# Attention in one transformer block on one core: TensorE's strips in seven visits a group of heads, maxima turned in two halves, query and key tiles by halves

## The chip, the cores and the metric

One core of one Trainium2 chip runs the whole kernel. The metric is the device time of one execution in microseconds (us), as a median of several runs. Everything is computed in float32 (some operands are split into a high and a low part so that TensorE's products keep float32 accuracy).

## The reference

The kernel computes a transformer block whose layer norms are modulated by a condition `c`. There are 4 batches of 1024 positions, a model width of 512, 16 heads of 32 elements, and a gated feed-forward layer of inner width 2048:

```python
mod = (silu(c) @ wmod).reshape(4, 6, 1, -1)
sa, ca, ga, sb, cb, gb = (mod[:, n] for n in range(6))
h = layernorm(x) * (1 + ca) + sa
q, k, v = split_heads(h @ Wq.T), split_heads(h @ Wk.T), split_heads(h @ Wv.T)
q, k = rope(q), rope(k)
scores = where(causal, q @ k.T / sqrt(32), -inf)
x = x + ga * ((softmax(scores) @ v) @ Wo.T)
h = layernorm(x) * (1 + cb) + sb
gate, up = split(h @ w_gate_up.T)
x = x + gb * ((silu(gate) * up) @ w_down.T)
```

(`ga` and `gb` are kept at least 0.25 away from zero.) The change is in the softmax and its products, and in how queries and keys are laid out for them.

## The kernel before

Four stages follow each other. `project` makes queries, keys and values of all heads and stores them in DRAM (`q_d`, `k_d`, `v_d`); `attend` computes the attention; `merge` multiplies by `Wo` and prepares the second layer norm; the last stage is the feed-forward layer. The change touches the end of `project`, the helper class that carries the maxima (its instance is `top`), and `attend`.

`attend` handles 16 groups, one after another: 4 batches with 4 groups of 4 heads (`HG`). Batches 1 and 2 run in a hardware loop, batches 0 and 3 are written out. A group has 12 steps (`NS`): step s takes one chunk `c` of 512 queries (2 chunks) and one block `j` of 128 keys, chunk 0 with 4 blocks and chunk 1 with 8. For each step and each of the four heads TensorE makes a transposed score (L891, out of 98 rows: 96 rows of split query and key terms, and two rows with ones in the key tile and the negated row maximum, high and low part, in the query tile, so that the product comes out with the maximum already taken off). ScalarE turns it into exponentials (L1048, `probs`, four buffers). GpSimd zeroes what lies above the diagonal (L1090, steps 0 to 3 and 8 to 11, whose products are narrower from step to step: 512, 384, 256 and 128 queries). TensorE then makes two things in strips of 32 columns of its array, one strip a head, all four heads side by side: the context by the values (`values`, L907) and the softmax sums by a tile of ones (`sums`, L923). To save some of the sums, the exponentials of steps 4, 5 and 6 (`POOLED`) are added up on GpSimd (L1111) and those of steps 9 and 10 (`LATE`) are added to that on VectorE (L980); the pooled result is summed in one step at the group's end.

Between these, TensorE makes the untransposed scores of the *following* group for its row maxima: 38 units of one or several products (L116) with a mask product on the diagonal (L122), in three banks of PSUM (`score`), each read by a maximum on VectorE (L131). After the last unit, VectorE merges two partial maxima (L146), TensorE turns them (L137), and VectorE negates them into a high and a low row (L149, L151). SP then stores them into the following group's query tile (L158). The first transposed scores of the following group wait for that store (`m_stored`, L888 and the wait ahead of it).

The order on TensorE comes from a planner that runs at build time: in each step it puts two heads' scores, the values of the step before, two more heads' scores, and the sums of the step before if it has any; units go where the planner's costs and a pace of 780 say that a bank is free.

SP issues, in this order, for a group: the context store of the group before's second chunk, the maxima's store for the following group, then (after the last strips of this group) the staging of the next batch's tiles into this group's place, and the context store of the first chunk. Staging is twelve DMAs of 256 KB (L169, 16 partitions each, four runs of 4 KB a partition) and one of V (L828, 512 KB). In the last batch, loads for `merge` take its place. All of these are on SP's one hardware queue. Before the first group, SP stages groups 2 and 3 of the first batch.

Of the kernel before, what the change touches and what calls it, by code (L numbers as in the profile page):

```python
# [24 lines left out]
P = 128  # L25
# [37 lines left out]
class RowMaxima:  # L63
# [7 lines left out]
    NU = len(UNITS) + 1  # L71
    assert NU % CR_UNIT == 0

    def __init__(self, nc, ctx):
# [10 lines left out]
        self.q, self.k = sb("q", [P, HG, S], F32R), sb("k", [P, HG, S], F32R)  # L85
# [3 lines left out]
        self.maxima = sb("maxima", [P, HG, self.QT])  # L89
        self.first = sb("first", [P, HG, self.QT // 2])  # L90
        self.m_hi, self.m_lo = sb("hi", [HG * self.QT, P], F32R), sb("lo", [HG * self.QT, P], F32R)
# [4 lines left out]
        operands = [self.ROWS + 2, HG, S]  # L96
# [10 lines left out]
    def products(self, pe, b, g, n, score, q, k):  # L107

        nc = self.nc
        first, heads, t, e, keys = self.UNITS[n]  # L110
        banks = score.shape[1]
        slot = n % banks
        pe.wait_ge(self.unit_read, (b * NG + g) * self.NU + n + 1 + self.CR_UNIT - banks)
        for i in range(heads):
            at = i * keys
            last = nc.tensor.matmul(score[:, slot, at:at + keys], q[0:self.ROWS, first + i, t * P:(t + 1) * P],  # L116
                                    k[0:self.ROWS, first + i, e * TILE:e * TILE + keys], start=i == 0, stop=True,
                                    skip_group_check=i > 0)
# [6 lines left out]
    def reduce(self, dve, b, g, n, score):  # L125

        i, heads, t, e, keys = self.UNITS[n]
        to = self.maxima[:, i:i + heads, t] if self.diagonal(t, e) else self.first[:, i:i + heads, t - self.QT // 2]
        dve.wait_ge(self.unit_done, (b * NG + g) * self.NU + n + 1)
        scored = score[:, n % score.shape[1], 0:heads * keys].rearrange("p (i k) -> p i k", k=keys)  # L130
        self.nc.vector.reduce_max(to, scored, AX.X).then_inc(self.unit_read, 1)  # L131

    def turn(self, pe, b, g, score):

        gg, n = b * NG + g, len(self.UNITS)
        pe.wait_ge(self.merged, gg + 1)
        self.nc.tensor.transpose(score[0:HG * self.QT, n % score.shape[1], 0:P],  # L137
                                 self.maxima[:].rearrange("p i t -> p (i t)"), self.ident[:]).then_inc(self.unit_done, 1)

    def negate(self, dve, b, g, score):  # L140

        nc, gg, n = self.nc, b * NG + g, len(self.UNITS)
# [1866 lines left out]
```

## Time and profile before

| what | us |
|---|---|
| median of 3 runs | 2170.19 |
| lowest and highest of them | 2167.07, 2180.64 |
| the profiled execution, its own time | 2173.55 |
| its span in the trace | 2171.8 |
| groups 0 and 1: first scores at | 360.62, 419.17 |
| groups 2, 13 and 15: first scores at | 463.81, 899.22, 977.68 |
| `merge`: first product at | 1013.66 |

The attention takes 653 of the 2171.8 us of the span. The difference between an execution's time and its span lies around the span. The mean granted clock of TensorE over the span is 0.97 of full speed.

### The profile page before, as it was taken

What the parts mean: (1) busy time and instruction counts of PE and PEld (TensorE: products, weight loads), DVE (VectorE), ACT (ScalarE), POOL (GpSimd) and SP (SyncE); (2) the same over time, 40 slices, a digit from 0 to 9 for tenths busy, and PEclk for the clock granted to TensorE, in tenths of its full rate; (3) what the DMA queues carried; (4) which work ended last, traced back from release to release, by engine and by line L of the source; (5) the groups of instructions that cost most, each with busy time, mean ns of one, the idle gap of its engine ahead of it and who ended that gap; (6) DMA issues with size and microseconds to landing.
All of it is one profiled execution on the core that took longest, in us unless ns stands there. A gap on an engine that the chain in (4) does not pass through costs nothing. (4 is left out here: it accounts for less than half of the span.)

```text
span 2171.8 us, 32012 instructions
## 1 busy us (share of the span) xinstructions
PE 2026.6 (93%) x10676; PEld 1480.3 (68%) x10676; DVE 1284.9 (59%) x1963; ACT 904.0 (42%) x1706; POOL 1070.4 (49%) x759
## 2 busy tenths in 40 slices
PE   6999986699999999999886999999999999999998
PEld 5888864355554555554765887878887887878876
DVE  7675654577777777774886555545554555445532
ACT  2222212355555565564113444345442454334522
POOL 4565542244443343445675455554375545654434
PEclk9999997899999999999998999999999999999999
DMA  7545549876776786612772212322123211422113
GB/s 280 194 167 193 141 150 170 123 113 103 109 111 102 111 111 101 117 50 79 239 273 97 73 49 73 112 75 67 54 88 107 77 52 52 133 68 73 39 39 107
DMA packets 178891, 242.83 MB, mean 112 GB/s; under 512 B 10256, under 2 KB 101680, under 8 KB 177712
## 3 DMA queue, kind: packets, MB, share of 16 engines
q1 hardware_dynamic: 172304, 231.37, 44.3%
q10 hardware_dynamic: 6432, 9.47, 1.3%
q8 instruction: 87, 1.43, 0.3%
q14 instruction: 68, 0.56, 0.1%
HBM read 164.77 MB, written 75.51 MB: 111 GB/s over the span
## 5 line engine op out<-in xcount | busy, mean ns | idle before, releaser
L1048 ACT ACTIVATE attend_probs<-attend_trans 128x512 f32<-128x512 f32 (+3 forms) x768 | 336.3, 493 | 287.2 <-PE attend_trans L891 284.2
L131 DVE TENSOR_REDUCE top_maxima<-attend_score 128x1 f32<-128x384 f32 (+3 forms) x330 | 196.6, 633 | 110.1 <-PE attend_score L122 110.0
L1090 POOL TENSOR_SCALAR_AFFINE_SELECT attend_probs<-attend_probs 128x512 f32<-128x512 f32 x128 | 81.5, 637 | 297.5 <-ACT attend_probs L1048 297.5
L131 DVE TENSOR_REDUCE top_first<-attend_score 128x1 f32<-128x512 f32 x240 | 155.4, 685 | 34.4 <-PE attend_score L116 33.9
L907 PE MATMUL attend_acc<-attend_probs,attend_vs 128*32 128x512 f32 (+3 forms) x1536 | 164.3, 500 | 1.1 <-POOL attend_probs L1090 0.7
L1642 PE MATMUL mlp_banks<-feed_rows_h,feed_w1h 128*128 128x512 f32 x448 | 141.3, 397 | 18.3 <-ACT mlp_hidden L1651 13.9
L1642 PE MATMUL mlp_banks<-feed_rows_h,feed_w0h 128*128 128x512 f32 x448 | 141.1, 397 | 14.8 <-issue 10.9
L1547 POOL TENSOR_TENSOR feed_w0l<-mlp_sums,feed_w0h 128x768 fp32r<-128x768 f32 (+1 forms) x62 | 80.1, 1292 | 132.1 <-ACT feed_w0h L1541 132.1
L1547 POOL TENSOR_TENSOR feed_w1l<-mlp_sums,feed_w1h 128x768 fp32r<-128x768 f32 (+1 forms) x62 | 80.2, 1293 | 131.4 <-ACT feed_w1h L1541 131.4
L1642 PE MATMUL mlp_banks<-feed_rows_l,feed_w1h 128*128 128x512 f32 x448 | 140.3, 395 | 0.0
L1642 PE MATMUL mlp_banks<-feed_rows_h,feed_w1l 128*128 128x512 f32 x448 | 140.2, 394 | 0.0
L1642 PE MATMUL mlp_banks<-feed_rows_l,feed_w0h 128*128 128x512 f32 x448 | 139.9, 394 | 0.0
L1642 PE MATMUL mlp_banks<-feed_rows_h,feed_w0l 128*128 128x512 f32 x448 | 139.6, 393 | 0.0
L1863 DVE TENSOR_TENSOR mlp_third<-mlp_banks,mlp_third 128x512 f32<-128x512 f32 x64 | 44.3, 692 | 156.3 <-ACT mlp_third L1651 156.3
L1791 ACT ACTIVATE mlp_hidden<-mlp_hidden 128x512 f32<-128x512 f32 x64 | 40.6, 634 | 221.6 <-DVE mlp_hidden L1859 221.6
L1111 POOL TENSOR_TENSOR top_v_out<-attend_probs 128x2048 f32<-128x2048 f32 x16 | 73.5, 4594 | 95.0 <-ACT attend_probs L1048 95.0
L1923 POOL TENSOR_TENSOR mlp_wd1l<-mlp_wd_raw,mlp_wd1h 128x512 fp32r<-128x512 f32 x32 | 59.7, 1864 | 110.0 <-ACT mlp_wd1h L1819 110.0
L1642 PEld LDWEIGHTS mlp_banks<-feed_rows_h,feed_w1h 128*128 128x128 f32 x448 | 84.6, 191 | 38.1 <-issue 16.4
L1766 PE MATMUL mlp_banks<-mlp_wd1h,mlp_hid1h 128*128 128x512 f32 x256 | 102.1, 399 | 8.8 <-POOL mlp_wd1l L1923 8.8
L1642 PEld LDWEIGHTS mlp_banks<-feed_rows_h,feed_w0h 128*128 128x128 f32 x448 | 86.0, 193 | 33.6 <-issue 15.4
L451 POOL TENSOR_TENSOR project_r_lo<-project_r,project_r_hi 128x1024 fp32r<-128x1024 f32 x32 | 77.0, 2405 | 51.1 <-ACT project_r_hi L493 51.1
L1766 PE MATMUL mlp_banks<-mlp_wd1l,mlp_hid1h 128*128 128x512 f32 x256 | 101.7, 397 | 0.0
(224 smaller groups left out, 5092.3 us busy)
## 6 DMA issues: line engine op xcount, KB each, us to landing
feed_raw<-w_guT SPq DMA_DIRECT2D x62, 512.0 KB, 4.4
mlp_wd_raw<-w_downT SPq DMA_DIRECT2D x64, 256.0 KB, 2.7
project_xt<-x SPq DMA_DIRECT2D x8, 1024.0 KB, 6.2
q_hi<-project_r_hi SPq DMA_DIRECT2D x16, 512.0 KB, 2.8
q_lo<-project_r_lo SPq DMA_DIRECT2D x16, 512.0 KB, 3.7
k_hi<-project_r_hi SPq DMA_DIRECT2D x16, 512.0 KB, 2.8
k_lo<-project_r_lo SPq DMA_DIRECT2D x16, 512.0 KB, 3.7
v<-top_v_out SPq DMA_DIRECT2D x32, 256.0 KB, 3.8
```

The lines of the kernel that those rows point to most:

```text
L131: self.nc.vector.reduce_max(to, scored, AX.X).then_inc(self.unit_read, 1)
L451: nc.gpsimd.tensor_tensor(r_lo[n % 2][:], r[n % 2][:], raw(r_hi[n % 2][:]), ALU.subtract).then_inc(r_lo_done, 1)
L907: last = nc.tensor.matmul(acc[i * DK:(i + 1) * DK, 0, off:], vs[g][:, j, i * DK:(i + 1) * DK], probs[s % BUFS][:, i, off:], start=j == 0, ...
L1048: nc.scalar.activation(probs[s % BUFS][:, i, off:], trans[:, (s * HG + i) % RING, off:], ACT.Exp, scale=SCALE).then_inc(exp_done, 1)
L1090: nc.gpsimd.affine_select(block_, block_, [[0, HG], [1, P]], ALU.is_ge, 0.0, base=0, channel_multiplier=-1).then_inc(masked, 1)
L1111: nc.gpsimd.tensor_tensor(total[:], so_far[:], probs[s % BUFS][:], ALU.add).then_inc(added, 1)
L1547: self.nc.gpsimd.tensor_tensor(lo, source, raw(hi), ALU.subtract).then_inc(self.w_lo_done, 1)
L1642: last = self.nc.tensor.matmul(banks[:, j % 2 * 3 + bank], self.w[j % 2][ws][:, w_at, k], self.rows[hs][:, rows_at, k], start=which in (1, ...
L1766: last = nc.tensor.matmul(banks[:, s], hid_s[j % 2][hs][:, s // SUB, s % SUB * P:(s % SUB + 1) * P], wd[j % 2][ws][:], start=j == 0 and on ...
L1791: nc.scalar.activation(hidden[:, j, 0], hidden[:, j, 0], ACT.Silu).then_inc(silu1_done, 1)
L1863: nc.vector.tensor_tensor(third[:, j % 2], banks[:, j % 2 * 3 + 2], third[:, j % 2], ALU.add).then_inc(up2, 1)
L1923: nc.gpsimd.tensor_tensor(wd[j % 2][1][:], wd_raw[j % 2][:], raw(wd[j % 2][0][:]), ALU.subtract).then_inc(wd_lo_done, 1)
```

## The change

On TensorE, the planner is gone. A table `VISITS` says after which step the strips run and for which steps, values and sums together: seven visits a group, the last of them (steps 10 and 11, with the pooled sum) after step 0 of the following group. A second table, `ITEMS`, says how many maxima items stand ahead of each head's scores. The sequence has 40 items: units 0 to 13, a turn of the first half of the queries, the other units, a turn of the second half. The last five items (`TAIL`) run in the steps 0 and 1 of the group that they belong to. Each half is negated and stored by itself; the first half is waited for at step 0, the second at step 4, where the second chunk begins. Query and key tiles are laid out half by half (`[P, 2, HG, TILE]`), and `q_d` and `k_d` have one row of 16 KB for each partition of a group's term; the weights of queries and keys and the rotary tables are permuted to match on the host, and `project` stores each result with twice as many DMAs. The late adds go from VectorE to GpSimd. ScalarE evacuates the second chunk's accumulators after step 1 of the following group. SP's order changes with all that.

```diff
-        self.q, self.k = sb("q", [P, HG, S], F32R), sb("k", [P, HG, S], F32R)
+        self.q, self.k = sb("q", [P, 2, HG, TILE], F32R), sb("k", [P, 2, HG, TILE], F32R)
...
+    SEQUENCE = [*range(14), "first", *range(14, len(UNITS)), "second"]
+    TURN = [SEQUENCE.index("first"), SEQUENCE.index("second")]
...
+    def bank_free(self, pe, b, g, at, banks):
+        before = next(n for n in range(at - 1, -self.NU - 1, -1) if n % self.NU % banks == at % banks)
+        pe.wait_ge(self.unit_read, (b * NG + g) * self.NU + before + 1 + self.CR_UNIT)
...
 def stage_terms(sp, b, g, q, k, q_d, k_d, staged):
-                sp.dma_start(raw(dst[at:at + HALF]), rows[b, g // 2, g % 2, a]).then_inc(staged, DMA)
+                sp.dma_start(raw(dst[at:at + HALF]).rearrange("f u i s -> f (u i s)"), rows[b, g // 2, g % 2, a]).then_inc(staged, DMA)
...
-                    to = dst[part].rearrange("(b g a p) (u s) -> b u g p a s", b=B, g=2, a=2, u=2)
-                    sp.dma_start(to[i, u, n % 2], raw(src[:])).then_inc(r_stored[n % 2], DMA)
+                    to = dst[part].rearrange("(b g a x) (u i s) -> b u g a x i s", b=B, g=2, a=2, u=2, i=HG)
+                    for a in range(2):
+                        sp.dma_start(to[i, u, n % 2, a], raw(src[:, a])).then_inc(r_stored[n % 2], DMA)
...
-    ORDER = (0, 1, HG, 2, 3, HG + 1)
-    PACE = 780
+    VISITS = {2: (0, 1), 4: (2, 3), 6: (4, 5), 7: (6,), 8: (7,), 10: (8, 9), 0: (10, 11)}
+    SUMMED = [s for s in range(NS) if s not in POOLED and s not in LATE]
+    ITEMS = (
+        (0, 1, 0, 3), (1, 1, 0, 2), (0, 1, 0, 1), (1, 1, 1, 1), (1, 1, 1, 1), (3, 0, 0, 1),
+        (0, 1, 1, 1), (1, 1, 1, 1), (1, 1, 1, 1), (0, 0, 1, 1), (1, 1, 0, 0), (0, 1, 1, 1),
+    )
+    TAIL = 5
...
             def group(b, g, first, last):
                 following = (b, g + 1) if g + 1 < NG else (b + 1, 0)
                 if not (first and g == 0):
-                    store(*before(b, g), 1)
+                    top.store(sp, b, g, 1, qs[g])
+                    sp.wait_ge(pv_done, (b * NG + g) * NS + CR_PV)
+                    sp.sem_inc(group_seen, 1)
+                    if g == 0:
+                        stage(b, NG - 1)
+                    elif not last:
+                        stage(b + 1, g - 1)
+                    else:
+                        load_for_merge(g - 1)
+                    for c in range(CH):
+                        store(*before(b, g), c)
                 if not (last and g == NG - 1):
-                    top.store(sp, *following, qs[following[1]])
-                if not last:
-                    sp.wait_ge(pv_done, ((b * NG + g) + 1) * NS + CR_PV)
-                    stage(b + 1, g)
...
-                store(b, g, 0)
+                    top.store(sp, *following, 0, qs[following[1]])
...
                 if s == 0 and i == 0:
-                    pe.wait_ge(top.m_stored, (gg + 2) * 2 * DMA)
+                    pe.wait_ge(top.m_stored, (2 * gg + 2) * 2 * DMA)
+                if s == LAST[0] + 1 and i == 0:
+                    pe.wait_ge(top.m_stored, (2 * gg + 3) * 2 * DMA)
...
+            def visit(b, g, steps):
+                for s in steps:
+                    values(b, g, s)
+                    if s == NS - 1:
+                        sums(b, g, None)
+                    if s in SUMMED:
+                        sums(b, g, s)
...
+                    if s == 1 and not (first and g == 0):
+                        evacuate(*before(b, g), 1)
...
                     if s in DIAG:
                         mask(b, g, s)
+                    if s - 1 in LATE:
+                        add_late(b, g, s - 1)
```

The order on TensorE, in the first group (group 0), before: the end of step 2 and the beginning of step 3. L923 are the sums of step 0, L907 with 384 columns the values of step 1, L891 scores, L116 and L122 maxima units of the following group.

```order
258 L116 MATMUL attend_score<-second_k,second_q 128x384
259 L122 MATMUL attend_score<-top_mask_r,top_ident_r 128x128
260 L923 MATMUL attend_acc<-attend_probs,attend_ones 32x512 x4
261 L116 MATMUL attend_score<-second_k,second_q 128x512
262 L122 MATMUL attend_score<-top_mask_r,top_ident_r 128x128
263 L116 MATMUL attend_score<-second_k,second_q 128x512
264 L122 MATMUL attend_score<-top_mask_r,top_ident_r 128x128
265 L891 MATMUL attend_trans<-top_q,top_k 128x128 x2
266 L116 MATMUL attend_score<-second_k,second_q 128x512
267 L122 MATMUL attend_score<-top_mask_r,top_ident_r 128x128
268 L907 MATMUL attend_acc<-attend_probs,attend_vs 32x384 x4
```

In the changed kernel, at the end of step 2 of the same group (scores are L907 there, values L923, sums L939, units L122 and L128):

```order
253 L122 MATMUL attend_score<-second_k,second_q 128x384
254 L128 MATMUL attend_score<-top_mask_r,top_ident_r 128x128
255 L907 MATMUL attend_trans<-top_q,top_k 128x128
256 L923 MATMUL attend_acc<-attend_probs,attend_vs 32x512 x4
257 L939 MATMUL attend_acc<-attend_probs,attend_ones 32x512 x4
258 L923 MATMUL attend_acc<-attend_probs,attend_vs 32x384 x4
259 L939 MATMUL attend_acc<-attend_probs,attend_ones 32x384 x4
260 L122 MATMUL attend_score<-second_k,second_q 128x384
261 L128 MATMUL attend_score<-top_mask_r,top_ident_r 128x128
```

The values and sums of steps 0 and 1, four parts with full-array products between them before, now stand behind one another.

The order on SP, before, from the maxima's store for a following group (L158) on: the store goes out first, and the staging waits for the last strips of the group in progress (`pv_done`).

```order
185 L158 DMA third_q<-top_hi 1x32x128 [waits top_unit_read]
186 L158 DMA third_q<-top_lo 1x32x128
187 L846 ISA
188 L169 ISA [waits attend_pv_done]
189 L169 DMA second_q<-q_hi 16x4x1024
190 L169 ISA
191 L169 DMA second_q<-q_hi 16x4x1024 x3
192 L169 DMA second_q<-q_lo 16x4x1024 x2
193 L169 DMA second_k<-k_hi 16x4x1024 x2
194 L169 DMA second_k<-k_lo 16x4x1024 x2
195 L169 DMA second_k<-k_hi 16x4x1024 x2
```

In the changed kernel, from the end of a staging (L196) on; L170 is the store of the first half for the following group:

```order
212 L196 DMA top_k<-k_hi 16x4096 x2
213 L837 DMA attend_vs<-v 128x8x128
214 L845 ISA
215 L847 REGISTER_ALU [waits attend_cn_done]
216 L847 DMA ctx<-attend_cn 128x512
217 L845 REGISTER_ALU
218 L847 ISA [waits attend_cn_done]
219 L847 DMA ctx<-attend_cn 128x512
220 L167 ISA
221 L170 DMA third_q<-top_hi 1x16x128 [waits top_unit_read]
222 L170 DMA third_q<-top_lo 1x16x128
```

The store for which a group's first scores wait has moved behind the staging and both context stores on the same queue; the second half's store stands ahead of the next staging.

## Rows read from the trace of the kernel before

**Rows 1.** The page: busy time of the engines; costliest groups, one row (exponentials).

```profile
PE 2026.6 (93%) x10676; PEld 1480.3 (68%) x10676; DVE 1284.9 (59%) x1963; ACT 904.0 (42%) x1706; POOL 1070.4 (49%) x759
...
L1048 ACT ACTIVATE attend_probs<-attend_trans 128x512 f32<-128x512 f32 (+3 forms) x768 | 336.3, 493 | 287.2 <-PE attend_trans L891 284.2
```

**Rows 2.** Windows: length, busy us of PE, PEld, DVE, ACT, POOL (count), clock, DMA.

```profile
419.20:463.80 44.60, 42.62 (x279) 21.93 (x280) 31.19 (x50) 22.46 (x50) 14.89 (x10) 0.93 0.69 96
463.80:899.20 435.40, 431.74 (x3071) 233.75 (x3071) 323.39 (x540) 251.41 (x572) 184.54 (x132) 1.00 0.75 108
899.20:977.70 78.50, 78.50 (x561) 42.50 (x560) 58.84 (x99) 49.21 (x111) 33.55 (x24) 1.00 0.20 69
977.70:1013.70 36.00, 32.37 (x243) 11.94 (x242) 12.62 (x15) 25.87 (x61) 21.46 (x14) 1.00 0.21 74
```

**Rows 3.** Timeline of PE, steps 5 and 6 of a group: start, us, instruction.

```profile
610.00 0.40 PE L116 MATMUL attend_score<-third_k,third_q 96*128 96x512 f32 x1
610.25 0.40 PE L891 MATMUL attend_trans<-second_q,second_k 98*128 98x512 f32 x1
610.58 1.06 PE L907 MATMUL attend_acc<-attend_probs,attend_vs 128*32 128x512 f32 x8
611.57 0.74 PE L116 MATMUL attend_score<-third_k,third_q 96*128 96x512 f32 x2
612.15 0.40 PE L891 MATMUL attend_trans<-second_q,second_k 98*128 98x512 f32 x1
...
612.68 0.45 PE L891 MATMUL attend_trans<-second_q,second_k 98*128 98x512 f32 x1
```

**Rows 4.** Timeline of PE, end of the same group and start of the next.

```profile
616.94 0.28 PE L137 MATMUL attend_score<-top_ident,top_maxima 128*32 128x128 f32 x1
...
623.61 1.04 PE L923 MATMUL attend_acc<-top_v_out,attend_ones 128*32 128x512 f32 x8
624.47 0.40 PE L923 MATMUL attend_acc<-attend_probs,attend_ones 128*32 128x128 f32 x8
624.80 0.44 PE L891 MATMUL attend_trans<-third_q,third_k 98*128 98x384 f32 x1
```

**Rows 5.** Timeline of VectorE, the two negations of that group.

```profile
617.36 0.28 DVE L149 TENSOR_SCALAR top_hi<-attend_score 32x128 fp32r<-32x128 f32 x1 [0.81 <-PE attend_score L137]
617.67 0.28 DVE L151 SCALAR_TENSOR_TENSOR top_lo<-attend_score,top_hi 32x128 fp32r<-32x128 f32 x1
```

**Rows 6.** Timeline of SP's issues: at the start, and behind the group of rows 4.

```profile
399.39 9.11 SPq L158 DMA_DIRECT2D second_q<-top_hi  x1
...
625.07 1.84 SPq L169 DMA_DIRECT2D second_q<-q_hi  x4
...
657.25 0.53 SPq L158 DMA_DIRECT2D attend_qs<-top_hi  x1
```

**Rows 7.** The maxima's store (L158) from 470 to 978 us: issue to landing.

```profile
DMA to landing us min/median/max: 2.1/2.2/3.4
```

**Rows 8.** DMA rate, 40 slices of 1 us from 585, from 624 and from 784.

```profile
GB/s 0 61 233 139 152 139 139 172 127 156 131 172 135 139 148 131 176 131 152 135 164 139 130 116 258 332 288 31 8 0 0 0 0 16 16 16 8 0 0 0
...
GB/s 0 0 193 148 147 107 156 98 143 115 131 131 123 131 123 131 119 143 119 147 102 156 107 156 107 136 92 218 320 396 51 0 0 0 16 16 0 0 16 0
...
GB/s 0 0 160 168 131 127 111 123 98 131 127 131 107 131 94 131 123 111 127 98 143 111 143 102 139 102 139 86 110 261 335 318 10 6 16 16 0 0 0 16
```

**Rows 9.** Windows at the end of group 0 and behind it, columns as in rows 2.

```profile
402.60:419.20 16.60, 0.29 (x3) 0.15 (x2) 2.03 (x4) 0.45 (x2) 1.90 (x2) 0.57 0.96 148
420.00:430.00 10.00, 10.00 (x69) 5.49 (x69) 3.37 (x6) 5.47 (x12) 1.27 (x2) 0.74 0.41 58
```

**Rows 10.** Timeline of all engines in the last group: GpSimd's pooled add and mask, VectorE's late add.

```profile
998.77 4.59 POOL L1111 TENSOR_TENSOR top_v_out<-top_v_out,attend_probs 128x2048 f32<-128x2048 f32 x1
...
1007.81 0.64 POOL L1090 TENSOR_SCALAR_AFFINE_SELECT attend_probs<-attend_probs 128x512 f32<-128x512 f32 x1 [2.07 <-ACT attend_probs L1048]
...
1008.55 1.23 DVE L980 TENSOR_TENSOR top_v_out<-top_v_out,attend_probs 128x1024 f32<-128x1024 f32 x1 [0.95 <-POOL attend_probs L1090]
```

More of the change, by code:

```diff
@@ new lines, in turn, with merge_halves @@
+    def turn(self, pe, b, g, half, score):
+        gg, at = b * NG + g, self.TURN[half]
+        self.bank_free(pe, b, g, at, score.shape[1])
+        if half:
+            pe.wait_ge(self.merged, gg + 1)
+        self.nc.tensor.transpose(score[0:HG * self.QT // 2, at % score.shape[1], 0:P],
+                                 self.maxima[:, half].rearrange("p i t -> p (i t)"), self.ident[:]).then_inc(self.unit_done, 1)
+    def merge_halves(self, dve, b, g):
+        dve.wait_ge(self.unit_read, (b * NG + g) * self.NU + self.TURN[1] + self.CR_UNIT)
+        self.nc.vector.tensor_tensor(self.maxima[:, 1], self.maxima[:, 1], self.first[:], ALU.max).then_inc(self.merged, 1)
@@ L162, in stage_terms, with item, read @@
+    def item(self, pe, b, g, at, score, q, k):
+        if at in self.TURN:
+            self.turn(pe, b, g, self.TURN.index(at), score)
+        else:
+            self.products(pe, b, g, at, score, q, k)
+    def read(self, dve, b, g, at, score):
+        if at in self.TURN:
+            if at == self.TURN[1]:
+                self.merge_halves(dve, b, g)
+            self.negate(dve, b, g, self.TURN.index(at), score)
+        else:
+            self.reduce(dve, b, g, at, score)
 def stage_terms(sp, b, g, q, k, q_d, k_d, staged):
@@ L422, in _ @@
             tile(NT // 2 - 1, 1, last=True)
-            for m in range(4 * UNITS_PAIR, len(top.UNITS)):
-                top.reduce(dve, 0, 0, m, turned)
-            top.negate(dve, 0, 0, turned)
+            for at in range(4 * UNITS_PAIR, top.NU):
+                top.read(dve, 0, 0, at, turned)
         @block.gpsimd
@@ L872, in _ @@
             batches(sp, group)
-            store(B - 1, NG - 1, 1)
+            for c in range(CH):
+                store(B - 1, NG - 1, c)
             sp.wait_ge(x_in, 2 * DMA)
@@ L943, in group @@
                             scores(*following, 0, part)
-                        if not final:
-                            for n in SLOTS[s * PARTS + at]:
-                                if n == 0:
-                                    pe.wait_ge(staged[following[1]], (following[0] + (following[1] > 0)) * STAGE)
-                                top.products(pe, *following, n, score, qs[following[1]], ks[following[1]])
-                            if s * PARTS + at == TURN_AT:
-                                top.turn(pe, *following, score)
-                values(b, g, NS - 1)
-                for n in SUMS[NS]:
-                    sums(b, g, n)
+                    if s == 0 and not (first and g == 0):
+                        visit(*before(b, g), VISITS[0])
+                    elif s in VISITS and s > 0:
+                        visit(b, g, VISITS[s])
             for i in range(HG):
```

215 lines of the change are left out of this document (94 added, 121 removed).

## The prediction

> **What bounds the kernel now.** I read the engine table first: TensorE (PE) is busy for 93% of the span [rows 1]. That average mixes four stages, so the second view was the table of stretches over the attention's sixteen head groups, cut at the first transposed-scores product of a group [rows 2]. In the eleven groups from 463.8 to 899.2 us PE is busy 431.74 of 435.40 us: a group costs 435.4/11 = 39.58 us, of which PE works 39.25; VectorE is busy 29.4 and GpSimd 16.8 in each. 899.2 to 977.7 gives two more groups at 39.25, with PE busy throughout. PE's own stream is the bound there. Three groups differ. The first ends in 16.6 us in which PE did 0.29 us of work, and right behind them the granted clock is 0.74 [rows 9]; the second takes 44.6 us; the last has no maxima of a following group beside it and takes 36.0.
>
> Third, the order in time on PE, for what a visit to the strips costs. A product over the full array has a pitch of 0.24 us (610.00 to 610.25), but 0.33 when strips follow (610.25 to 610.58); a strip step of 512 columns alone takes 0.99 (610.58 to 611.57); and two full products behind it take 0.58 instead of 0.48 [rows 3]. Inside a visit of three steps a 512-column step takes 0.86 (623.61 to 624.47) [rows 4]. So one visit costs 0.09 + 0.13 + 0.10 = 0.32 us beside its streaming.
>
> Fourth, SP and its transfers. Each group's staging of the next batch's query and key tiles (twelve DMAs of 256 KB, then V and two context stores) goes out just behind the last strips (624.80 to 625.07) and the rows of the maxima 32 us later, at 657.25 [rows 4, 6]. In slices of 1 us the queue works for 27 of them at its shortest, 29 in the group just named, 30 at its longest, most of it at only 90 to 170 GB/s [rows 8]. So the rows meet an empty queue and land in 2.2 us (median) [rows 7].
>
> **The change part by part.** *Visits.* A group of before has 18 (eleven of values alone, six of sums alone, one of three steps at its end; the named twenty are steps). Seven remain: 11 × 0.32 = 3.5 us less per group. The strips' columns are the same.
>
> The Trainium skill, "TensorE: Matmul & The Clock Gate", Part 3, The mechanism, says that weight loads overlap products in flight only when their row group differs; strips here share all rows, so by that rule each step would keep its own exposed load and joining would save less (without the 0.10, 0.22 a visit, 2.4 us a group). The 0.86 us for 512 columns inside a visit, beside 0.99 alone, speaks against it.
>
> *What PE gets in addition.* A second transpose of the maxima: 0.1. Item 0 of the next sequence takes the same score bank as the second turn, so it waits for the negation: from the turn's start at 616.94 to the end of the second negated row at 617.95 it is 1.0 us [rows 4, 5], with one score product to cover it: 0.8 exposed. ScalarE's two copies of the accumulators now sit between the exponentials of steps 1 and 2; at the 0.49 us of an exponential, its nearest row [rows 1], they delay it by 1.0, and I count half, 0.5 (0 to 1.0). So a group bounded by PE would take 39.25 − 3.5 + 1.4 = 37.2 us (bounds 36.6 to 38.0, with the bank's wait hidden or not too).
>
> *The store of the first half.* This is what decides. Before, the rows of maxima went to SP ahead of the staging; now SP issues the second half's rows of its own group, waits for the last strips of the group before, issues the whole staging and two context stores, and only then the first half's rows, for which the first scores of the next group wait. All are one queue. Its order holds in this trace: at the start the first row issued at 399.39, behind two stagings, took 9.1 us to issue, and PE stood until 419.2 [rows 6, 9]. So a group has a second loop: from its first scores, PE runs the rest of iteration 11 and iteration 0: four scores of 512 and, in proportion, four of 384 columns (0.24 and 0.18 each: 1.7), seven maxima products with their masks (0.29 each, what 612.15 to 612.68 holds beside one score: 2.0) [rows 3], the strips of steps 10 and 11 with the pooled sum (1024 columns at 1.68 ns, and a visit: 2.05): 5.8; second turn and negation 1.0; two issues of 0.53, 1.1; first packet 1.0 behind the first issue [rows 6, 8]; the queue's 29; the rows' landing 1.2 (0.5 to 2.2, since they are issued long before) [rows 7]. Sum 39.1 us, 39.2 with the semaphores between. That is 2.0 over the PE bound and what a group takes now: the saved visits turn into a wait of 2 us a group for the first half's rows. It holds for the periods of groups 1 to 12, which stage.
>
> *The layout.* Each DMA of the staging writes the same 16 partitions with runs of 16 KB in place of four of 4 KB. No run of 16 KB stands in this trace. At the rate of the queue's fast end (258 to 396 GB/s, V and the context) the 3.1 MB would take some 10 us, and PE would bind at 37.2; at the slowest slices of the staging (86 to 98 GB/s) some 34 us, with the rest 38, and a group 48 [rows 8]. I take no change, the nearest row. The Trainium skill, "SBUF — State Buffer", Door 1: The DMA port swizzle, ties the rate to the ports that the partitions reach; 16 partitions reach 4 of 16, by its figures an estimate of 28.9 us for the twelve (43 us a group), whatever the run. The trace is faster than that already: the whole queue, V and context too, is through in 27 to 30.
>
> *Late adds.* Two adds of 1536 and 1024 elements a partition move from VectorE to GpSimd, whose 4.59 us for 2048 makes 3.44 and 2.30 [rows 10]. GpSimd goes to 22.5 of 39 us, and from the exponential of step 10 its chain is 0.64 + 3.44 + 0.64 + 2.30 = 7.0 us, beside about 7.7 us of PE's work (iterations 10, 11, 0). Hidden by a margin of 0.7; each microsecond beyond it would go straight into the loop above. In the last group nothing covers it: the mask of step 10 starts at 1007.81, so the adds end at 1008.45 + 3.44 + 0.64 + 2.30 = 1014.8, against 1008.55 + 1.23 = 1009.8 now: +5.0 (0 to 5) [rows 10].
>
> *The rest.* Stores in project are split in two issues on an SP that waits for data; the first group's wait is set by the same two stagings: 0 (−4 to +4). The 3.66 us that PE stands idle over eleven groups of before [rows 2] fall into the new wait.
>
> **The sum**, against the profiled execution's 2173.55 us: groups 2 to 12, 11 × (39.2 − 39.58) = −4.2; group 1, whose opening runs at the lower clock, 42 in place of 44.6: −2.6; groups 13 and 14, without staging, 2 × (37.2 − 39.25) = −4.1; last +5.0. Together −5.9, 2167.7. The median of the runs shown is 3.4 below that execution, so I expect a median of 2164. A difference of 1% (22 us) is about what a measurement of this kernel tells from none.
>
> **The rivals.** *Faster: the queue gives way.* If the long runs drain a staging 2 us sooner or more, groups fall to the PE bound: 11 × −2.1 (the idle 0.3 a group stays), −4 for group 1, −4.1, +5, and −4 at the start: −30, or 2140. For it: the queue already varies by 3 us with equal bytes [rows 8]; against: partitions and bytes are the same. *Slower: the loop through SP's queue is longer than the old group.* A queue of 32 us in place of 29, from less even long runs, gives T = 42.2: 11 × 2.6 − 4.1 + 5 + 0 = +30, 2200. It decides from a queue of about 31.5 us on, 1.5 above the longest seen. *GpSimd late:* adds slowed until the pooled sum is 1 us late put 14 us on the forecast, 2178; for it a margin of only 0.7 us, against it the new wait, which gives GpSimd 2 us more. *The saving is smaller* (the weight-load rule's case, a group at 38.3 by PE): the queue hides that, 2 us more in groups 13 and 14, 2166.
>
> **How the numbers follow.** Forecast (within 1%, with the last two rivals) 0.42: the loop's 39.2 comes from six rows, each good to some tenths, but the queue from 27 to 30. PE-bound and faster 0.34: two microseconds of queue or of opening suffice, and nothing in the rows excludes that. Slower 0.24: the longer queue 0.16, GpSimd late by over 2 us or a half's wait that I have not seen 0.08. The range 2134 to 2206 takes in both main rivals; the forecast's own is 2150 to 2180.
>
> **What would show it.** Right: seven strip visits a group; PE's wait in front of a group's first scores, released by the DMA of the maxima's rows, about 2 us in groups 2 to 12 and none in 14; group length 39 to 39.5 there and near 37 in 13 and 14; GpSimd near 22.5 us a group; PE behind GpSimd at the end by some 5 us. Wrong: no DMA wait at the first scores (then groups near 37), staging slices above 170 GB/s, the first half's rows landing long before their need, or PE waiting for GpSimd at the pooled sum in every group.

## The result, and the profile after

The changed kernel is slower: 2227.98 us, median of 4 runs (2215.01 to 2234.6), against 2174.66 for the kernel before in the runs that stand beside them; the ratio is 1.024 (95% interval 1.0203 to 1.0277). The forecast was 2164 with 2206 as its upper end. The profiled execution after has 2226.51 us and a span of 2224.8, 53.0 more than the span before. Of all runs here and below, one of e4_before_visits (3037.02 us, at a granted clock of 0.6) was in the slow state and is left out, and the single run of e7_last_split is of unknown state.

First, the stretches between the first scores of the groups, cut as in [rows 2]: group 1, groups 2 to 12, group 13, group 14, and the last group up to the first product of `merge`. The columns are the length, the busy time of PE, PEld, VectorE, ScalarE and GpSimd with their counts, TensorE's granted clock, and the DMA share and rate.

```profile
414.80:458.90 44.10, 41.07 (x280) 25.07 (x280) 30.77 (x53) 23.28 (x52) 17.77 (x11) 0.91 0.68 97
458.90:938.10 479.20, 434.71 (x3080) 267.01 (x3080) 296.90 (x539) 252.12 (x572) 248.84 (x157) 0.92 0.70 98
938.10:976.70 38.60, 37.91 (x280) 23.65 (x280) 27.12 (x49) 22.99 (x52) 20.60 (x13) 0.96 0.20 70
976.70:1016.20 39.50, 37.68 (x285) 22.55 (x281) 27.66 (x49) 26.29 (x60) 22.90 (x15) 1.00 0.20 69
1016.20:1061.40 45.20, 35.00 (x256) 15.91 (x252) 21.45 (x19) 23.62 (x56) 33.20 (x18) 0.96 0.18 59
```

Groups 2 to 12 take 479.20 us in place of 435.40 [rows 2]: 43.56 a group and not 39.58, which makes 43.8 of the 53 us. PE is busy for 39.5 us of each, but at a clock of 0.92, where it was 1.00 before. The first group (360.98 to 414.79) is 4.7 shorter than before and the last 9.2 longer, partly because the last strips and five items of a group now run inside the following one. What comes after the attention takes 1163.4 us against 1158.1 without a change in its code; over the experiments below the same code takes from 1155.5 to 1162.4, a spread of 7 us, so these 5 us cannot be put down to the change.

Second, the waits of PE from the first scores of group 2 to those of group 13: what waited for what, us in all, times, longest.

```profile
PE attend_trans L907 <- DMA attend_qs<-top_lo: 11.7, 3, 4.4
PE attend_trans L907 <- DMA top_q<-top_lo: 7.7, 3, 2.9
PE attend_score L122 <- DVE top_lo L162: 7.3, 11, 0.7
PE attend_trans L907 <- DMA second_q<-top_lo: 7.3, 3, 3.0
PE attend_trans L907 <- DMA third_q<-top_lo: 7.1, 3, 3.5
```

Twelve times, in groups 2 to 13, the first scores of a group (L907 now) wait for the DMA of the maxima's rows: 33.8 us, 2.8 a time (0.5 in group 2, 1.9 to 4.4 in the others). Before, the waits of this kind were the one at the start and one of 0.4. And eleven times item 0 of the next sequence waits 0.7 us for the negation, as the prediction had it.

Third, PE's timeline in one group shows what a wait of 3.00 us brings behind it.

```profile
584.39 0.83 PE L923 MATMUL attend_acc<-attend_probs,attend_vs 128*32 128x384 f32 x8
588.22 0.50 PE L907 MATMUL attend_trans<-second_q,second_k 98*128 98x512 f32 x1 [3.00 <-DMA second_q<-top_lo]
...
591.91 0.73 PE L122 MATMUL attend_score<-second_k,second_q 96*128 96x512 f32 x1
592.45 0.31 PE L128 MATMUL attend_score<-top_mask_r,top_ident_r 128*128 128x128 f32 x1
592.55 0.73 PE L122 MATMUL attend_score<-second_k,second_q 96*128 96x512 f32 x1
...
597.24 0.28 PE L146 MATMUL attend_score<-top_ident,top_maxima 128*16 128x128 f32 x1
```

Two masked units have a pitch of 0.64 us (591.91 to 592.55), more than twice the 0.29 of [rows 3]. So the second turn comes 9.0 us behind the group's first scores and not 5.8. The granted clock of ten microseconds from the first scores on, in four of the groups:

```profile
588.20:598.20 10.00, 9.41 (x53) 5.95 (x53) 5.22 (x10) 4.63 (x10) 3.54 (x4) 0.66 0.00 0
768.60:778.60 10.00, 9.24 (x73) 6.86 (x74) 7.04 (x13) 6.45 (x16) 4.26 (x5) 1.00 0.15 30
809.20:819.20 10.00, 9.97 (x47) 6.96 (x51) 4.91 (x8) 4.13 (x8) 3.45 (x4) 0.51 0.01 2
898.80:908.80 10.00, 9.31 (x74) 6.95 (x75) 7.17 (x14) 6.51 (x17) 3.92 (x5) 1.00 0.11 23
```

In eight of the eleven groups the clock is at its lower level (1.2 in place of 2.4 GHz) for some 7 to 10 of these 10 us; in three (groups 2, 9 and 12) it stays up. The lengths follow: from start to start, 41.9, 40.6 and 39.4 us with the clock up, 43.3 to 45.5 in the others (one that holds the edge of the hardware loop over batches 1 and 2 has 48.4; before, the group there had 42.2). Only the group of 39.4 us comes near the forecast's 39.2.

Fourth, SP's issues in the group of 588.22, and the DMA rate over 40 slices of 1 us from 598.

```profile
599.79 2.77 SPq L196 DMA_DIRECT2D top_q<-q_hi  x4
...
607.12 11.32 SPq L847 DMA_DIRECT2D ctx<-attend_cn  x2
618.60 2.28 SPq L170 DMA_DIRECT2D third_q<-top_hi  x1
620.92 1.79 SPq L170 DMA_DIRECT2D third_q<-top_lo  x1
```

```profile
GB/s 0 24 9 115 213 197 49 213 16 229 16 229 33 197 66 131 131 115 147 82 180 66 197 33 221 66 197 16 66 120 287 359 240 10 0 16 0 0 0 0
```

The rows of the first half (L170) are issued at 618.60 and land when the queue is through, just ahead of the next first scores at 632.16, 13.6 us later. The queue works from slice 3 to slice 32, 30 us. Runs of 16 KB come in a more jagged beat than those of 4 KB [rows 8]. From the first issue to the last landing, the twelve loads take 28.5 us in the mean of the eleven groups (27.4 to 30.3), where they took 27.0 (24.2 to 29.4); kernels that keep the runs of 4 KB also come to 28.1 and 28.3 (e4_before_visits and e8_before_replanned below), so the difference is not shown to be the layout's.

### The profile page after: what moved, and what is told of

The parts are those of the page before. It is cut to its first block and busy times, and to the rows that moved or that the text cites. A ratio compares the mean times of both kernels' runs of the same rounds, so it can differ in the third digit from the quotient of the medians.

```text
span 2224.8 us, 32345 instructions
## 1 busy us (share of the span) xinstructions
PE 2029.2 (91%) x10692; PEld 1526.5 (69%) x10692; DVE 1249.6 (56%) x1963; ACT 903.9 (41%) x1706; POOL 1163.1 (52%) x791
## 5 line engine op out<-in xcount | busy, mean ns | idle before, releaser
L923 PE MATMUL attend_acc<-attend_probs,attend_vs 128*32 128x512 f32 (+3 forms) x1536 | 163.5, 516 | 1.4 <-POOL attend_probs L1101 1.4
L1887 DVE TENSOR_TENSOR mlp_third<-mlp_banks,mlp_third 128x512 f32<-128x512 f32 x64 | 44.3, 692 | 156.7 <-ACT mlp_third L1675 156.7
L1815 ACT ACTIVATE mlp_hidden<-mlp_hidden 128x512 f32<-128x512 f32 x64 | 40.6, 634 | 222.1 <-DVE mlp_hidden L1883 222.1
L1666 PEld LDWEIGHTS mlp_banks<-feed_rows_h,feed_w1h 128*128 128x128 f32 x448 | 85.5, 192 | 38.2 <-issue 15.8
L1790 PE MATMUL mlp_banks<-mlp_wd1h,mlp_hid1l 128*128 128x512 f32 x256 | 102.1, 399 | 0.0
## 6 DMA issues: line engine op xcount, KB each, us to landing
feed_raw<-w_guT SPq DMA_DIRECT2D x62, 512.0 KB, 4.4
```

The source lines that it names most:

```text
L923: last = nc.tensor.matmul(acc[i * DK:(i + 1) * DK, 0, off:], vs[g][:, j, i * DK:(i + 1) * DK], probs[s % BUFS][:, i, off:], start=j == 0, ...
L1666: last = self.nc.tensor.matmul(banks[:, j % 2 * 3 + bank], self.w[j % 2][ws][:, w_at, k], self.rows[hs][:, rows_at, k], start=which in (1, ...
L1790: last = nc.tensor.matmul(banks[:, s], hid_s[j % 2][hs][:, s // SUB, s % SUB * P:(s % SUB + 1) * P], wd[j % 2][ws][:], start=j == 0 and on ...
L1887: nc.vector.tensor_tensor(third[:, j % 2], banks[:, j % 2 * 3 + 2], third[:, j % 2], ALU.add).then_inc(up2, 1)
```

## The experiments

The theory: the first half's rows, behind the staging in SP's queue, hold each group to a loop longer than PE's work; PE stands for 2 to 4 us in each; behind the stand the clock falls; and since the loop begins with PE's work, the lower clock lengthens it and keeps the stand alive. The main rival: PE's own stream got longer, by waits for banks, GpSimd's longer chain or strips in bigger pieces. Each kernel is named by the short label of its expectation.

**The queue.** e1_first_by_act issues the first half's rows on ScalarE's queue:

```diff
-                if not (last and g == NG - 1):
-                    top.store(sp, *following, 0, qs[following[1]])
...
+                    if s == 7 and not (last and g == NG - 1):
+                        following = (b, g + 1) if g + 1 < NG else (b + 1, 0)
+                        top.store(act, *following, 0, qs[following[1]])
```

> The changed kernel, but the first half's rows go out on ScalarE's queue (behind the exponentials of step 7) instead of behind the staging on SP's. Theory A (the loop through SP's queue, stretched by the lower clock behind each wait): the wait in front of a group's first scores goes, the granted clock stays at 1.00, groups 2 to 12 take about 38 us in place of 43.6, total 2228 - 11 x 5.5 = about 2167. Rival B (the 16 DMA engines are full, so rows land late from any queue): groups stay above 42, total 2210 to 2230. Rival C (PE waits for banks, GpSimd or ScalarE, not for the rows): groups stay at 41 to 43 with other waits named.

It took 2166.96 us (10 runs, ratio to before 0.9961, interval 0.9935 to 0.9988): 61 us less than the changed kernel. Stretches of groups 2 to 12, and of three groups among them:

```profile
455.50:887.50 432.00, 413.85 (x3085) 251.29 (x3081) 298.61 (x539) 249.65 (x572) 247.20 (x155) 0.98 0.78 109
535.80:573.70 37.90, 36.87 (x284) 22.41 (x280) 27.02 (x49) 22.73 (x52) 22.75 (x15) 1.00 0.81 114
573.70:612.10 38.40, 36.99 (x280) 22.87 (x280) 27.34 (x49) 22.73 (x52) 22.92 (x15) 1.00 0.80 110
612.10:649.60 37.50, 36.77 (x281) 22.45 (x281) 26.92 (x49) 22.69 (x52) 21.70 (x15) 1.00 0.81 115
```

The eleven groups take 39.3 us each in the mean, the eight of them that run at the full clock throughout 37.4 to 39.9. Theory A stands for the length of the groups, and what B and C expected of it does not come. Four waits of 0.3 to 1.9 us for the rows are left, and the clock is at 0.98 over the eleven groups.

B's mechanism is not refuted, though. The rows that ScalarE's queue sends from 470 to 880 us, beside a staging each:

```profile
DMA to landing us min/median/max: 11.0/13.0/15.1
```

Without a staging beside them, in groups 13 and 14, they land in 1.8 to 1.9 us. So they are as late behind their issue as those behind the staging in SP's queue (11.0 to 13.6 us), and in ten of the eleven groups the second of them lands 0.2 to 0.5 us behind the last of the twelve loads. What the other queue gains is that they go out at about 24 us behind the first scores and not at 30, and are through ahead of V and the context stores, which end some 3 us later (41.1 us against 37.8 in the group of 535.8). That brings the loop down to about PE's own time, with little to spare.

**The clock.** e2_warm leaves the queue as it is and lets PE work in the time of the wait; the products added are written over:

```diff
                 if s == 0 and i == 0:
+                    if not (isinstance(b, int) and b == 0 and g == 0):
+                        pe.wait_ge(exp_done, (gg * NS + s) * HG + i + 1)
+                        for _ in range(10):
+                            nc.tensor.matmul(trans[:, 0], ks[g][0:ROWS, 0, 0, 0:P], qs[g][0:ROWS, 0, 0, :], start=True, stop=True)
                     pe.wait_ge(top.m_stored, (2 * gg + 2) * 2 * DMA)
```

> The changed kernel with ten products of 512 columns, whose result is overwritten, in front of a group's first scores, so that PE works 2.4 us of the time in which it now stands. Theory A (the wait drops the clock, and the lower clock lengthens the loop): granted clock 1.00 at the groups' openings, last strips of the group before end at +6.2 us in place of +9 to 10, groups about 40.3, total about 2192. Rival (the lower clock hides behind the queue or does not come from the wait): groups stay at 43 to 44, total 2220 to 2235; if the products come on top, 2255.

2208.4 us (4 runs, ratio 1.0166, interval 1.012 to 1.0212): with 2.6 us of useless work a group (ten products), 20 us faster than the changed kernel. Groups 2 to 12 together, the first 10 us of one and the whole of it:

```profile
461.90:915.90 454.00, 435.73 (x3191) 268.29 (x3189) 295.33 (x539) 249.56 (x572) 249.22 (x155) 0.99 0.73 104
583.10:593.10 10.00, 9.28 (x73) 6.83 (x74) 7.06 (x14) 6.46 (x16) 4.11 (x5) 1.00 0.07 16
583.10:623.70 40.60, 39.39 (x291) 24.21 (x291) 26.82 (x49) 22.74 (x52) 22.94 (x15) 1.00 0.74 106
```

The second turn starts 6.1 us behind the first scores (583.10 to 589.21), and ten of the eleven groups take 40.0 to 41.2 us; the one with the loop's edge takes 48. So the loop through the queue makes 40.6 us at the full clock, and the lower clock the rest up to 44. The total gained less than the 36 expected: groups 2 to 12 are 25 us shorter in all, as the loop's edge costs what it did, and groups 13 and 14, which have no queue to wait for, get 1 to 2 us longer each.

**The late adds.** e3_late_dve moves them back to VectorE (`add_late` with `dve` for `pool`, called behind items 31 and 34).

> The changed kernel with the two late adds back on VectorE. Theory A: they are hidden in all groups but the last, where the pooled sum comes 4 to 5 us earlier; total about 2223. Rival (GpSimd's longer chain delays the last strips in every group and so the loop): 1 to 2 us less a group, total 2200 to 2212.

2232.76 us (4 runs, ratio 1.0267, interval 1.0221 to 1.0314), no faster than the changed kernel, and groups 2 to 12 take 44.5 us each and not 1 to 2 us less: the rival does not hold. The last group, from its first scores to `merge`, takes 45.4 us with the adds on VectorE as it took 45.3 with them on GpSimd:

```profile
1034.30:1079.70 45.40, 38.61 (x256) 17.30 (x252) 17.78 (x22) 23.64 (x56) 20.44 (x13) 0.85 0.16 59
```

But PE is busy for 38.61 us of it at a clock of 0.85, where it was 35.00 at 0.96, and its waits for GpSimd, 1.9 us for the pooled sum and 1.4 for a mask in the changed kernel, are gone. So the equal length does not show that the adds cost nothing there: they cost up to 3.3 us of waits, which the lower clock hides in this run. The prediction had 5.0.

**The visits alone.** e4_before_visits is the kernel before with the strips joined:

```diff
-                        if part == HG:
-                            if s >= 1:
-                                values(b, g, s - 1)
-                        elif part > HG:
-                            for n in SUMS[s]:
-                                sums(b, g, n)
+                        if part == HG:
+                            pass
+                        elif part > HG:
+                            if s in VISITS:
+                                visit(b, g, VISITS[s])
...
-                values(b, g, NS - 1)
-                for n in SUMS[NS]:
-                    sums(b, g, n)
+                visit(b, g, (NS - 2, NS - 1))
```

> The kernel before with nothing changed but the strips in seven visits a group (values and sums joined, two steps at a time), so the visits alone. By 0.32 us for each of eleven visits a group: 3.5 us less in 15 groups, groups about 35.8 and total 2120 to 2125, unless the rows meet the queue (3.3 + 0.3 + 1 + 29 + 1.2 = 34.8 us, just below). Rival (weight loads stay exposed): 2.4 us a group, total about 2137. Rival (strips in bigger pieces make ScalarE and PE wait for each other): 0 to -1 us a group, total 2160 to 2175.

2208.4 us (4 runs from 2191.91 to 2212.32, ratio 1.0166, interval 1.0106 to 1.0226): slower than before, and outside all three expectations. In the profiled execution, the shortest of the four, groups take 40.1 and 41.7 us in turn, and the one with the loop's edge 44.1. Two rows of waits from groups 2 to 14:

```profile
PE attend_score L116 <- DVE top_maxima L131: 13.1, 26, 0.5
PE attend_trans L893 <- ACT attend_probs L1055: 7.0, 27, 0.4
```

These are 1.5 us a group that were not there, in front of units (VectorE has not yet read the bank) and of scores (ScalarE has not); in every second group the clock dips as well, to a mean of 0.96, for some 1.6 us. A group is 0.9 to 2.5 us longer than the 39.25 of before and not 3.5 shorter, so this explains a third to a half of the 4.4 to 6.0 us that are missing; the rest stays open here. e8_before_replanned tells the planner where the strips now stand, so that it places the units for it:

```diff
-            else:
-                now += sum(width(of) for of in (SUMS[s] if ORDER[part] > HG else [s - 1] if s else [])) * 1.9 + 60
+            elif ORDER[part] > HG and s in VISITS:
+                now += sum(width(of) * (1 + (of in SUMMED)) for of in VISITS[s]) * 1.7 + 330
```

> The kernel before with seven visits a group, as in e4_before_visits, but with the planner's costs told where the strips now stand, so that it spreads the maxima units over the stretches between them. Theory A (e4 lost the visits' 3.5 us because PE ran its units faster than VectorE reads their three banks): waits for VectorE in front of units shrink, groups at 36.5 to 37.5, total 2140 to 2150. Rival (the turn now comes late enough that the first scores wait 1 to 2 us for the rows, and the clock falls): groups 39 to 41, total 2165 to 2195.

2218.48 us (4 runs, ratio 1.019, interval 1.0154 to 1.0225). That is slower than its rival too, and far from its theory. PE's listed waits for VectorE go, and others come: about 1.1 us for the rows at a group's first scores, and short ones within the stretches. Its timeline between two visits, of PE and then of VectorE and of a weight load (PEld) in the same stretch:

```profile
614.57 0.40 PE L894 MATMUL attend_trans<-second_q,second_k 98*128 98x512 f32 x1
614.83 0.50 PE L116 MATMUL attend_score<-third_k,third_q 96*128 96x512 f32 x1
615.16 0.39 PE L894 MATMUL attend_trans<-second_q,second_k 98*128 98x512 f32 x1
...
617.56 0.40 PE L894 MATMUL attend_trans<-second_q,second_k 98*128 98x512 f32 x1
617.82 0.50 PE L116 MATMUL attend_score<-third_k,third_q 96*128 96x512 f32 x1
618.15 0.39 PE L894 MATMUL attend_trans<-second_q,second_k 98*128 98x512 f32 x1
...
614.09 2.47 DVE L131 TENSOR_REDUCE top_first<-attend_score 128x1 f32<-128x512 f32 x4
614.83 0.19 PEld L116 LDWEIGHTS attend_score<-third_k,third_q 96*128 96x128 f32 x1 [0.30 <-DVE top_first L131]
```

A score and a unit take 0.59 us (614.57 to 615.16, 617.56 to 618.15) where they take 0.48 at PE's own pitch [rows 3]. VectorE reads four banks one behind the other in 2.47 us here, 0.62 each, and the weight load of a unit waits for it; so in this stretch VectorE sets the pace, and PE's rows count as busy all the same. That strips between single scores gave VectorE its time, and that joining them costs the rest of the missing time, is a reading of this stretch and not measured over a group.

The converse is e6_act_split: the first-by-ScalarE kernel, with the changed kernel's table of items, and the strips taken apart again into 18 visits.

```diff
+                        if part == 1 and s > 0:
+                            values(b, g, s - 1)
                     if s == 0 and not (first and g == 0):
-                        visit(*before(b, g), VISITS[0])
-                    elif s in VISITS and s > 0:
-                        visit(b, g, VISITS[s])
+                        visit(*before(b, g), (NS - 1,))
+                    elif s > 0 and s - 1 in SUMMED:
+                        sums(b, g, s - 1)
```

> The first-by-ScalarE kernel with the strips taken apart again into 18 visits (values of step s - 1 behind the second head's scores of step s, its sums at the step's end), all else as there. By 0.32 us a visit, eleven more of them make 3.5 us a group: groups about 41.5 at full clock, total about 2167 + 14 x 3.5 = 2216. Rival (joined visits cost PE as much in waits for banks and exponentials as they save): groups stay at 38 to 39, total 2160 to 2180.

2204.11 us (4 runs, ratio 1.0124, interval 1.0094 to 1.0153), 37 more than e1_first_by_act. One group with the clock up:

```profile
623.80:665.10 41.30, 39.91 (x282) 21.71 (x282) 28.46 (x49) 23.64 (x52) 22.43 (x15) 1.00 0.74 104
```

Groups at the full clock take 40.7 to 41.4 us here and 37.4 to 39.9 in e1_first_by_act, in the median 41.3 and 38.2: 3.1 us for eleven visits, of which 0.6 is a wait of the second turn for VectorE (7.1 us in ten groups) that e1_first_by_act hardly has. So with this table of items the joined visits save 2.5 to 3.1 us of the 3.5 that they were priced at; in the order of before they do not.

**A stand alone.** e9_before_wait puts a stand into the kernel before and changes nothing else: ten dependent copies of 128 columns on ScalarE, for which the first scores also wait.

```diff
+                    for n in range(10):
+                        act.wait_ge(idled, (b * NG + g) * 10 + n)
+                        nc.scalar.activation(scratch[:], top.ident[:], ACT.Copy).then_inc(idled, 1)
                     exps(*((b, g + 1) if g + 1 < NG else (b + 1, 0)), 0)
...
+                    if not (isinstance(b, int) and b == 0 and g == 0):
+                        pe.wait_ge(idled, gg * 10)
```

> The kernel before, with ten copies of 128 columns on ScalarE between the exponentials of step 11 and of the next step 0, for which the first scores of a group also wait: a stand of some 2 to 3 us in front of each group and nothing else. If a stand costs itself alone, groups take 39.3 + 2.5 and the total is about 2210. If it also brings the lower clock behind it, as in the changed kernel, openings show 0.5 to 0.7 of the clock for some 6 us and groups take 44 to 45: total about 2250.

2268.62 us (4 runs, ratio 1.0435, interval 1.0404 to 1.0467). Its wait row, two openings and a group:

```profile
PE attend_trans L894 <- ACT attend_scratch L1071: 50.3, 13, 4.0
```

```profile
553.20:563.20 10.00, 10.00 (x75) 5.85 (x79) 3.76 (x7) 5.89 (x14) 1.27 (x2) 0.83 0.44 60
...
642.60:652.60 10.00, 9.99 (x63) 5.39 (x63) 2.42 (x5) 5.67 (x12) 1.15 (x2) 0.66 0.31 49
...
597.90:642.60 44.70, 40.70 (x279) 21.70 (x279) 29.40 (x49) 25.78 (x62) 16.76 (x12) 0.96 0.67 96
```

A stand of 3.9 us (50.3/13) makes groups of 44.5 to 46.3 us where they were 39 to 39.9: 5 to 7 us for 3.9, with the clock down behind it. The length goes with the clock of the first 10 us: 44.5 to 44.8 us at 0.83, 45.2 to 45.5 at 0.74 or 0.75, 46.0 to 46.3 at 0.66. The stand was longer than the 2.5 us meant, so the two expected totals do not fit it; by itself it would make 43.3. The group with the loop's edge took 65.3 us, 20 us of the total that stay unexplained.

**The last group and a version that beats both.** e7_last_split is e1_first_by_act with 18 visits in the last group alone.

> The first-by-ScalarE kernel with 18 visits in the last group alone, where no maxima products stand between the strips. If the joined visits make the last group long there (PE and ScalarE waiting for each other), it loses 3 to 5 us of its length; if it is the last five items and strips of the group before that it now holds, it stays.

One run alone: 2161.9 us, but the last group takes 47.0 us from its first scores to `merge`, and 45.3 in e1_first_by_act. So the joined visits are not what makes it long. PE's listed waits there come to 10.2 us in the changed kernel, 2.2 before: 4.2 for ScalarE's exponentials, 2.7 for VectorE, which splits `wo` just then, 1.9 for the pooled sum and 1.4 for a mask on GpSimd. e5_act_bank is e1_first_by_act with three edits: the second turn shares the bank of the item before it (which it waits for anyway), the rows of the first half go out one step earlier, and VectorE's split of `wo` stands behind the last reads.

```diff
+    def slot(self, at, banks):
+        return (at - (at == self.TURN[1])) % banks
...
-                    if s == 7 and not (last and g == NG - 1):
+                    if s == 6 and not (last and g == NG - 1):
...
+                if final:
+                    (hi, lo), unsplit = to_split[0]
+                    dve.wait_ge(side_hi_done, KT)
+                    nc.vector.tensor_tensor(lo[:], unsplit[:], raw(hi[:]), ALU.subtract).then_inc(side_lo_done, 1)
```

> The first-by-ScalarE kernel, with the second turn in the bank of the item before it (so that item 0 of the next sequence no longer waits for the negation), the first half's rows issued one step earlier (behind the exponentials of step 6), and VectorE's split of wo moved behind the last five reads of the last group. Theory A (group bound by PE at 36.8 us of work and 0.7 of that bank's wait): 0.7 us less in 14 groups, 2.7 us less at the last group's opening, and fewer openings at the lower clock since the rows land before they are needed: about 2150. Rival (what PE saves in one place it waits for VectorE's maxima or for ScalarE in another): 2160 to 2170.

2153.8 us (6 runs, ratio to before 0.9907, interval 0.9882 to 0.9932), the fastest here, about 1% below the kernel before. Two of its groups:

```profile
520.40:557.80 37.40, 36.88 (x285) 22.42 (x281) 27.06 (x49) 22.73 (x52) 22.46 (x15) 1.00 0.80 115
557.80:595.00 37.20, 36.68 (x283) 22.32 (x280) 27.15 (x49) 22.71 (x52) 22.37 (x15) 1.00 0.81 113
```

PE's waits for VectorE's `top_lo` are gone, four of 0.4 to 1.3 us for the rows' DMA are left, groups at the full clock take 37.2 to 39.2 (five of them 37.2 or 37.3), and the last group is at 44.3. The first two groups together take 82 us here, 95 in e1_first_by_act and 103 before; e7_last_split, the same as e1_first_by_act there, takes 88, so how much of that belongs to the edits is not settled.

## Why the prediction was wrong

The forecast was no change, 2164 us, within 2134 to 2206; it came out 53 us slower. The step that failed is the sum of the loop through SP's queue, "Sum 39.1 us, 39.2 with the semaphores between", as the length of groups 2 to 12, and in it the 5.8 us of PE's work that open the loop. The length measured 43.56, and 11 × 4.36 = 48 us of the 64 between the forecast and the result are there.

*What was right.* That there is a loop: the first scores wait for the first half's rows, which wait for the staging (PE's wait rows, and e1_first_by_act). Its terms at full clock, roughly: 6.1 us to the second turn in e2_warm for 5.8, the queue 30 us for 29, groups of 39.4 to 41.9 where the clock stayed up and 40.6 in e2_warm, 1.4 above the sum. The visits, in size: 0.23 to 0.28 us each for 0.32 (e6_act_split). A group that only PE binds: 37.4 to 38.0 us in the four groups of e1_first_by_act at the full clock with neither a stand behind them nor the loop's edge, for 37.2; the 37.2 of e5_act_bank are no confirmation, as the bank's wait that the sum holds is gone there. The bank of item 0: 0.7 us for 0.8. The layout: not over 1.5 us in the twelve loads.

*What failed.* The term "PE runs the rest of iteration 11 and iteration 0 ... 5.8" was priced at the full clock, though the same sum put a stand of 2 us right ahead of it, every time. The lower clock behind a stand was in the rows, [rows 9], and was used for group 1 alone. With the clock down the second turn comes at 9 to 10.3 us and the loop at 43.3 to 45.5. Averaged over the eleven groups the negation ends at 10.0 us where 6.8 was expected, 3.2 of the 4.4; the queue, from there to the next first scores, took 33.6 for 32.4, the other 1.2. (The loop's edge is 0.4 of the 4.4; it cost 2.9 us once before, too, and is not in the 39.2.) The stand lasts as long as the loop is longer than PE's work, which it is at either clock, so nothing takes it away again.

The Trainium skill, "TensorE: Matmul & The Clock Gate", HAM oscillation — how this bites in real kernels, tells of a loop whose DMA wait throttles TensorE again in each round. In that example of the Trainium skill the wait is some 3 to 5 us, longer than the 2 us of the forecast; the stands of 2.3 to 4.4 us here had the lower clock behind them in eight of the eleven groups. As an estimate, with all of the 5.8 us at half the clock the loop would take up to 45 us; those eight took 43.3 to 48.4. This belonged to the forecast as a rival: behind a stand in every round comes the price of the lower clock, here 3 to 4 us, and that decides the sign.

*Smaller misses.* The late adds on GpSimd cost nothing that the time of e3_late_dve shows, but its trace puts up to 3.3 us on the last group, for the 5.0 of the sum; first and last group together came out at +4.5 for the +5 that was forecast for the last alone, which is luck: the first is 4.7 us shorter, and the last 9.2 longer, by 2.6 us more of PE's work and 8 us more of the waits named above (without the 2.7 for VectorE's split, in e5_act_bank, it is only 1.0 shorter). Group 1 took 44.1 us and not 42. Groups 13 and 14 took 38.6 and 39.5 in place of 37.2: the one opened at the lower clock behind a stand of 1.9 us, and the other shows 1.8 us of waits (0.7 for `top_lo`, 0.6 for ScalarE, 0.5 for the merge) where 1.3 were counted; its other 1.8 us stay open.

*The rivals.* "Slower: the loop through SP's queue is longer than the old group" is the one that came true, by another price: mainly a slower PE in front of the queue, and only 1.2 us a group from the queue itself. That the visits save less was given 2 us; in the order of before they save nothing (e4_before_visits, e8_before_replanned), which no rival had.

## What to carry to other kernels

When a sum leaves TensorE standing for some microseconds in every round of a loop, price the work behind the stand at the lower clock too, above all where that work is the loop's own first part. A small store on which the next round waits should not be issued behind a large transfer on the same queue. Another engine's queue took 61 us off the changed kernel and left it 0.4% faster than before, 0.9% with three more edits; but the rows still landed only with the last of the loads beside them, so look at the landing and not only at the queue. And pieces of work that look like interruptions (strips between scores) may be the time in which other engines empty their banks: joined in two orders here they cost more than they saved, in a third they paid.

## What the runs showed of the hardware

The clock fell behind stands of 1.9 to 4.4 us in most groups and stayed up behind stands of 2.45 and 2.87 us in two, so a stand of this length does not decide it alone; how deep the openings fell (0.50 to 0.83 of full speed over 10 us) varied as much. It also fell without a stand: in e4_before_visits it was at 0.50 from 508.6 to 512.0 us, after 5.9 us in which PE was busy for 4.89 and waited for 0.52 at the longest. Rows of 8 KB sent from ScalarE's queue beside a staging landed 11.0 to 15.1 us after their issue, as late as behind the staging in SP's own queue (11.0 to 13.6), and in 1.8 to 1.9 us where no staging ran. Staging loads in runs of 16 KB, each of them into 16 partitions, kept the queue about as long as those of 4 KB (in the mean 28.5 and 27.0 us for the twelve, each group within 3 us of that).
